# 36 row maxima of the first attention group moved into the projection stage

## The chip, the cores and the metric

The kernel runs on one core of a Trainium2 chip. The metric is device time in microseconds of one execution; lower is better. A core has TensorE (PE, matrix products and transposes), VectorE (DVE), ScalarE (ACT) and GpSimd (POOL), which run their own instruction streams and meet only at semaphores. SyncE (SP) does no arithmetic here: it waits on semaphores and issues the DMA transfers.

## The reference

The program is a two-layer language-model tower over 2 batches of 1024 tokens, 256 channels, float32. The part that matters here is the attention of layer 1:

```
q, k, v = W x of the layer-normed rows          (16 heads of 16 channels)
score   = q k^T / 4, above the diagonal -inf
attn    = softmax(score);  out = Wo (attn v)
```

Before it come the token embedding, layer 0's attention (squared softplus instead of softmax) and a mixture of experts; behind it an MLP with GELU.

## The kernel before

Stages run one after another, each in a block of its own: at a block's end all five engines meet, and none starts the next block earlier.

**The projection stage of layer 1** (`qkv_phase(1, ...)`, from line 437) works batch after batch. A batch has NF = 8 units of q and k: unit u is 128 channels by 512 tokens, made by six matrix products (`products`, line 942), as float32 is split in a high and a low part. Each unit is then cut into three bfloat16 parts in a ring of four buffers (`splits`): ScalarE takes the high part (L504), VectorE the remainder (`remainders`, L463), GpSimd the middle and the low part (L488, L490). SyncE stores the three parts to the DRAM scratch `qk_parts` (L571). ScalarE may refill a buffer only when the store of four units earlier has landed (`qk_out`). In batch 0 the eight v tiles are made between the q and k units; in batch 1 all eight q and k units come first, then the eight v tiles (six products each, copied out by ScalarE at L510). q and k units use banks 4 and 5 of `ps`, v tiles banks 6 and 7, the transposes ahead of them (`ln_tensor`, L214) banks 0 to 3.

**Operands of attention** (`load_stack`, L595): the 16 heads of a batch make four groups of four heads, so there are NG = 8 groups. A group's operands, `stacks[:, i]`, are 12 transfers of 16 partitions and 128 KB each, read back from the scratch. `stacks` has three slots. Group 0's loads (batch 0) are issued between the stores of batch 1, one and a half per unit after a wait on the stores of batch 0 and the first of batch 1.

**The attention stage** (`softmax_attention`, from line 1363) needs each score row's maximum first. `MAXES` lists 48 pieces of a group: for n = 0 to 3, for each of four heads j, the query tiles t = n and t = 7 - n, with the keys in pieces of up to 512. That is three pieces for each n and head, with 1152 score columns together. For each piece TensorE computes scores (L1422, and a mask product of 128 columns at L1425 where the piece meets the diagonal) in one of three banks, and VectorE reduces them (`reduce_max`, L1489) into `mx1` or `mx2`. Then `join` (L1493) takes the larger of both, TensorE transposes the result (L1431), VectorE negates it and cuts it into three bfloat16 parts (L1502 to L1509), and `send_maxima` on SyncE writes them by three small DMAs of 8 KB into three extra rows of `stacks` (L1396), where the score product of the softmax adds them. Only then can the main loop's step 0 begin: its first instruction on TensorE (L616) waits for `m_out`. From group 1 on, the maxima of the next group are taken inside the loop.

At the start of the attention stage SyncE first issues the 24 loads of groups 1 and 2, then waits for `ones_done` (a GpSimd memset of the extra rows, L1532), then for the maxima of group 0, and sends them. All these transfers are issued on the one queue of SyncE.

The order of the work is written out by hand; nothing is planned by costs.

Of the kernel before, what the change touches and what calls it, by code (L numbers as in the profile page):

```python
# [12 lines left out]
AX = mybir.AxisListType  # L13

P = 128
# [5 lines left out]
def lm_tower(nc, ids, W0, w1_tok, wqkv0, wproj0, bproj0, router_w, router_b, expert_w, expert_b,  # L21
# [75 lines left out]
    with ExitStack() as ctx:  # L97
# [14 lines left out]
        def sb(name, shape, dt=F32, scope=ctx):  # L112
            return scope.enter_context(nc.sbuf_tensor(name, shape, dt))
# [28 lines left out]
        sd = sb("sd", [P, NT])  # L142
        rsd = sb("rsd", [P, NT])
        gap = sb("gap", [P, 4, NT])

        xn_all = sb("xn_all", [P, NT, D])
        wq_hl = [sb(f"wq_hl{n}", [P, KC, 3 * D], F32R) for n in range(2)]
# [18 lines left out]
        def reach(n):  # L166

            return 1 + (max(n, 0) if isinstance(n, int) else n)
# [264 lines left out]
        def row_moments(dve, t):  # L433
            dve.wait_ge(comb_done, 1 + 2 * (t + 1))
            nc.vector.bn_stats(stats[:, t, :], h[:, t, :]).then_inc(st_done, 1)

        def qkv_phase(layer, v_all, stacks):
            with ExitStack() as scope:
                x_hl = [sb(f"qkv_x{layer}{n}", [P, KC, NT * P], F32R, scope=scope) for n in range(2)]
# [15 lines left out]
                @block.vector  # L455
                def _(dve):
                    def remainders(b, units=range(NF)):
                        m = b + m0
                        for u in units:

                            dve.wait_ge(qk_hi, 1 + NF * m + u + 1)
                            dve.wait_ge(qk_lo, reach(NF * m + u - 3))
                            nc.vector.scalar_tensor_tensor(rest[:, u % 4, :], ps[:, 4 + u % 2, :], factor(u),  # L463
                                                           splits[:, u % 4, 0, :], ALU.mult,
                                                           ALU.subtract).then_inc(qk_r, 1)
                    ln_low_parts(dve, n0, x_hl, 0)
                    if layer == 0:
                        remainders(0)
                    else:
                        for u in range(NF):  # L470
                            remainders(0, [u])
                            add_rows(dve, TB + u, rows_back)
                            if u >= 1:
                                row_moments(dve, TB + u - 1)
                        row_moments(dve, NT - 1)
                        ln_moments(dve, n0 + 1, 1)
                        ln_rows(dve, n0 + 1, 1)
                    ln_low_parts(dve, n0 + 1, x_hl, 1)
                    remainders(1)

                @block.gpsimd
                def _(pool):
# [43 lines left out]
                @block.tensor  # L526
                def _(pe):
                    def qk(b, units=range(NF)):
                        m = m0 + b
                        pe.wait_ge(xlo_done, 1 + 4 * (m + 1))  # L530
                        for u in units:
                            qk, f, c = u // 4, u // 2 % 2, u % 2

                            pe.wait_ge(qk_r, 1 + max(NF * m + u - 1, 0))
                            products(ps[:, 4 + u % 2, :],
                                     lambda x, k: w_hl[x][:, k, qk * D + f * P:qk * D + (f + 1) * P],
                                     lambda x, k: x_hl[x][:, k, b * T + c * 512:b * T + (c + 1) * 512],
                                     KC).then_inc(qk_ps, 1)

                    def v(b, tiles=range(TB)):  # L540
                        for t in tiles:

                            pe.wait_ge(v_done, 1 + max(TB * (m0 + b) + t - 1, 0))
                            products(ps[:, 6 + t % 2, 0:D],
                                     lambda x, k: x_hl[x][:, k, b * T + t * P:b * T + (t + 1) * P],
                                     lambda x, k: w_hl[x][:, k, 2 * D:3 * D], KC).then_inc(v_ps, 1)
                    ln_tensor(pe, n0, normed(0))
                    pe.wait_ge(wq_lo, 1 + layer + 1)
                    if layer == 0:
                        qk(0)  # L550
                        ln_tensor(pe, n0 + 1, normed(1))
                        v(0)
                    else:
                        for u in range(NF):
                            qk(0, [u])
                            v(0, [u])
                        ln_tensor(pe, n0 + 1, normed(1))
                    qk(1)
                    v(1)

                @block.sync
                def _(sp):
                    if layer:
                        load_rows_back(sp, 1, rows_back)
                    for b in range(B):
                        m = m0 + b
                        for u in range(NF):
                            qk, f, c = u // 4, u // 2 % 2, u % 2
                            sp.wait_ge(qk_lo, 1 + NF * m + u + 1)
                            dst = scratch[layer, qk, :, b * D + f * P:b * D + (f + 1) * P, c * 512:(c + 1) * 512]  # L570
                            sp.dma_start(dst.rearrange("r p t -> p r t"),  # L571
                                         splits[:, u % 4, :, :]).then_inc(qk_out[u % 4], 16)
                            if b == 0:
                                continue

                            if u == 0:
                                for x in range(4):
                                    sp.wait_ge(qk_out[x], 1 + 16 * (NF // 4 * m + (1 if x == 0 else 0)))
                            load_stack(sp, layer, 0, 0, stacks, STACK_ROWS[2 * u:2 * u + 2])
                    for x in range(4):  # L580
                        sp.wait_ge(qk_out[x], 1 + 16 * NF // 4 * (m + 1))

# [8 lines left out]
        def load_stack(sp, layer, it, i, stacks, rows_=STACK_ROWS):  # L591

            for qk, r, part in rows_:
                src = scratch[layer, qk, part, bass.ds(it * CW, CW), :]
                sp.dma_start(stacks[r * HD:(r + 1) * HD, i, qk, :, :],  # L595
                             src.rearrange("(j d) t -> d j t", d=HD)).then_inc(stack_in[layer][i], 16)
# [767 lines left out]
        def softmax_attention(v_all, stacks, attn):  # L1364
# [8 lines left out]
            with ExitStack() as scope:  # L1373
# [2 lines left out]
                oT = sb("oT1", [P, 512], scope=scope)  # L1376
                dsum = sb("dsum1", [P, 4, 4], scope=scope)
                rden = sb("rden1", [P, 4, 4], scope=scope)
                mx1 = sb("mx1", [P, 4, TB], scope=scope)
                mx2 = sb("mx2", [P, 4, TB], scope=scope)  # L1380
                m_rest = sb("m_rest", [4 * TB, P], scope=scope)
                m_parts = sb("m_parts", [4 * TB, 3, P], BF16, scope=scope)
                block = scope.enter_context(nc.Block())
# [27 lines left out]
                def _(pe):  # L1411
                    def maxes(n, i, units):
                        for w in units:
                            j, t, k0, keys = MAXES[w]
                            diag = k0 + keys == (t + 1) * P
                            if w == 0 and not (isinstance(n, int) and n == 0):

                                pe.wait_ge(m_step, 1 + 4 * (n - 1) + 2)

                            pe.wait_ge(am_done, reach(NM * n + w - 2))  # L1420
                            bank = MAX_BANKS[w % 3]
                            scores = nc.tensor.matmul(ps[:, bank, 0:keys], stacks[0:KR, i, 0, j, t * P:(t + 1) * P],  # L1422
                                                      stacks[0:KR, i, 1, j, k0:k0 + keys], start=True, stop=not diag)
                            if diag:
                                scores = nc.tensor.matmul(ps[:, bank, keys - P:keys], identb[:], mask_qk[:],  # L1425
                                                          start=False, stop=True)
                            scores.then_inc(am_ps, 1)

                    def max_rows(n):
                        pe.wait_ge(am_all, 1 + n + 1)  # L1430
                        nc.tensor.transpose(ps[0:4 * TB, MAX_BANKS[0], 0:P], mx1[:].rearrange("p j t -> p (j t)"),  # L1431
                                            ident[:]).then_inc(mT_ps, 1)
                    pe.wait_ge(stack_in[1][0], 1 + 16 * 12)
                    maxes(0, 0, range(NM))
                    max_rows(0)

                    def step(it, rnd, i, s):
# [42 lines left out]
                def _(dve):  # L1480
                    def maxes(n, units):
                        for w in units:
                            j, t, k0, keys = MAXES[w]
                            dve.wait_ge(am_ps, 1 + NM * n + w + 1)
                            if w == 0:

                                dve.wait_ge(mT_ps, 1 + n)
                            dst = (mx2 if k0 else mx1)[:, j, t:t + 1]
                            nc.vector.reduce_max(dst, ps[:, MAX_BANKS[w % 3], 0:keys], AX.X).then_inc(am_done, 1)  # L1489
# [6 lines left out]
                    def parts(n):  # L1496
# [11 lines left out]
                        dve.wait_ge(m_step, 1 + 4 * n + 3)  # L1508
                        nc.vector.tensor_tensor(m_parts[:, 2, :], m_rest[:], m_parts[:, 1, :],  # L1509
                                                ALU.subtract).then_inc(m_step, 1)  # L1510
                    maxes(0, range(NM))
                    join(0)
                    parts(0)

# [248 lines left out]
```

## Time and profile before

| | us |
|---|---|
| timed runs: median of 3 (lowest, highest) | 1150.16 (1146.83, 1151.38) |
| the profiled execution's own time | 1139.5 |
| its span, first to last instruction | 1137.8 |
| PE busy | 890.9 (78%) |
| DVE busy | 816.3 (72%) |
| ACT busy | 648.6 (57%) |
| POOL busy | 502.2 (44%) |

The shares of busy time are means over stages with different limits. The stage around the change is a small part of the span: batch 1 of the projection lies at 709 to 732 us, the first group's maxima at 733 to 756 us, and the main loop of the attention begins at 761 us. In rows of the trace L942 is line 942 of the kernel, x12 is a count of instructions, `a<-b` is output and input, and what stands in brackets is the idle time of the engine ahead of the row and who ended it. SPq is SyncE's instruction stream; its time is that of issuing, not of the transfer. PEclk is the granted TensorE clock as a share of 2.4 GHz, so 0.50 is 1.2 GHz.

### The profile page before, as it was taken

The page shows a single profiled execution, that of the slowest core. Times are in us where ns is not written, and L with a number is a line of the kernel's source. Part 1 is how long each engine was busy: PE and PEld are TensorE (multiplying, and loading weights), DVE is VectorE, ACT ScalarE, POOL GpSimd, SP SyncE. Part 2 cuts the span into 40 slices and gives each one's busy share as a digit, 9 for nine tenths or more (in the row PEclk, how much of TensorE's full clock was granted, in tenths as well). Part 3 has the DMA queues.
Part 4 walks back from the last instruction along what each step waited for, and adds up shares of the span by engine and source line. Part 5 has one row for each costly group of instructions (what it writes and reads, how often), then busy time and mean ns, then how long its engine had stood idle before and what let it go on. Part 6 is the DMA issues. An engine that isn't in the chain of part 4 may idle for free. (4 is left out here: it accounts for less than half of the span.)

```text
span 1137.8 us, 17589 instructions
## 1 busy us (share of the span) xinstructions
PE 890.9 (78%) x5479; PEld 499.2 (44%) x5479; DVE 816.3 (72%) x1458; ACT 648.6 (57%) x851; POOL 502.2 (44%) x419
## 2 busy tenths in 40 slices
PE   5978676666776776773999917779999899988698
PEld 4766222222222222472666616534444344436597
DVE  0842999999999999465777758478777677724744
ACT  2543898988988989421333213315555555574574
POOL 5245888888888887603566405720000000000400
PEclk9999678788777778785999969959999999999799
DMA  6335740340440000056222244760444213000001
GB/s 207 117 107 183 99 56 14 43 56 0 55 55 0 0 1 1 1 201 243 70 88 86 70 135 139 198 80 2 57 57 57 40 20 56 2 2 1 1 24 52
DMA packets 46314, 76.19 MB, mean 67 GB/s; under 512 B 7648, under 2 KB 28384, under 8 KB 45856
## 3 DMA queue, kind: packets, MB, share of 16 engines
q1 hardware_dynamic: 41216, 60.80, 24.3%
q0 software_dynamic: 5024, 14.42, 4.1%
q8 instruction: 44, 0.72, 0.3%
q14 instruction: 30, 0.25, 0.1%
HBM read 53.11 MB, written 21.89 MB: 66 GB/s over the span
## 5 line engine op out<-in xcount | busy, mean ns | idle before, releaser
L616 PE MATMUL ps<-stacks 96*128 96x512 bf16 (+7 forms) x768 | 222.0, 367 | 113.2 <-DVE soft_probs L799 98.7
L825 POOL TENSOR_TENSOR soft_probs<-soft_probs 128x1024 f32<-128x1024 f32 x144 | 272.5, 1895 | 53.8 <-DVE soft_probs L799 53.0
L1489 DVE TENSOR_REDUCE mx<-ps 128x1 f32<-128x512 f32 (+3 forms) x384 | 183.8, 546 | 61.1 <-PE ps L1425 53.0
L1472 ACT ACTIVATE probs<-ps 128x1024 f32<-128x1024 f32 (+2 forms) x160 | 148.2, 938 | 122.1 <-PE ps L620 93.8
L789 DVE TENSOR_SCALAR xn_all<-ps 128x1024 f32<-128x1024 f32 x144 | 174.0, 1209 | 17.5 <-PE ps L620 14.6
L616 PEld LDWEIGHTS ps<-stacks 96*128 96x128 bf16 (+1 forms) x768 | 74.0, 105 | 251.2 <-DVE soft_probs L799 183.2
L799 DVE TENSOR_TENSOR soft_probs<-ps,xn_all 128x1024 f32<-128x1024 f32 x144 | 175.6, 1220 | 7.1 <-ACT xn_all L773 6.1
L771 ACT ACTIVATE xn_all<-xn_all 128x1024 f32<-128x1024 f32 x144 | 152.0, 1055 | 31.6 <-DVE xn_all L789 27.7
L773 ACT ACTIVATE xn_all<-xn_all 128x1024 f32<-128x1024 f32 x144 | 152.2, 1057 | 4.6
L1422 PE MATMUL ps<-stacks 96*128 96x512 bf16 (+3 forms) x384 | 115.7, 352 | 16.8 <-DVE mx L1489 11.5
L645 PE MATMUL ps<-soft_probs,vg 128*32 128x512 f32 (+3 forms) x768 | 108.8, 665 | 14.3 <-ACT oT L653 9.7
L620 PE MATMUL ps<-mask_kq,identb 128*128 128x128 bf16 x512 | 106.1, 238 | 0.0
L606 POOL COPY xn_all<-v_attn 128x512 f32<-128x512 f32 x8 | 4.8, 614 | 198.4 <-PE ps L645 198.4
L1297 PE MATMUL ps<-ew,ffn_xT 128*128 x156 | 75.0, 604 | 0.6 <-DVE ffn_xT L1161 0.3
L1422 PEld LDWEIGHTS ps<-stacks 96*128 96x128 bf16 x384 | 36.9, 99 | 82.6 <-DVE mx L1489 64.7
L645 PE MATMUL ps<-probs,xn_all 128*32 128x512 f32 (+3 forms) x768 | 71.7, 492 | 0.0
L1597 POOL TENSOR_TENSOR h<-h,b_sb 128x256 f32 x16 | 13.4, 877 | 111.0 <-POOLq L850 108.4
L1225 ACT ACTIVATE ffn_xT<-ffn_xT 128x256 f32<-128x256 f32 x39 | 16.3, 418 | 80.5 <-DVE ffn_xT L1161 80.5
L942 PE MATMUL ps<-qkv_x,wq_hl 128*128 128x512 f32 x192 | 52.3, 418 | 10.4 <-DVE rest L463 5.3
L1425 PE MATMUL ps<-mask_qk,identb 128*128 128x128 bf16 x256 | 56.6, 232 | 0.0
L1056 POOL DMA_INDIRECT y_rows<-xn_all,sidx x39 | 38.5, 987 | 41.0 <-DVE xn_all L1183 40.7
L488 POOL CAST splits<-rest 128x512 bf16<-128x512 f32 x32 | 21.1, 658 | 80.2 <-DVE rest L463 80.1
(197 smaller groups left out, 1423.6 us busy)
## 6 DMA issues: line engine op xcount, KB each, us to landing
stacks<-qk_parts SPq DMA_DIRECT2D x192, 128.0 KB, 5.8
qk_parts<-splits SPq DMA_DIRECT2D x32, 384.0 KB, 2.8
ew<-in_expert_w SPq DMA_DIRECT2D x8, 768.0 KB, 10.9
eb<-in_expert_b SPq DMA_DIRECT2D x1, 3072.0 KB, 21.1
raw_w<-in_w SPq DMA_DIRECT2D x2, 1024.0 KB, 9.1
x_rows<-xn_all SPq DMA_DIRECT2D x2, 1024.0 KB, 10.0
ffn_xT<-y_rows SPq DMA_DIRECT2D x8, 256.0 KB, 4.1
stacks<-y_rows SPq DMA_DIRECT2D x8, 256.0 KB, 4.5
```

Of the source, the lines that this page charges most:

```text
L616: last = nc.tensor.matmul(ps[:, first_bank + bank, col:col + cols], stack[0:rows_, 1, j, i * P:(i + 1) * P], stack[0:rows_, 0, j, q0:q0 + ...
L620: last = nc.tensor.matmul(ps[:, first_bank + bank, col:col + P], identb[:], mask_kq[:], start=False, stop=True)
L645: last = nc.tensor.matmul(ps[32 * j:32 * j + 32, bank, 512 - cols:512], vg[:, i, j, :], prob(u)[:, half, col:col + cols], start=(i == 0), ...
L771: nc.scalar.activation(x, x, ACT.Exp).then_inc(e_done, 1)
L773: nc.scalar.activation(x, x, ACT.Ln, bias=1.0).then_inc(ln_done, 1)
L789: nc.vector.tensor_scalar(units.filled(soft[:, ring(i, s)], s), sc(i, s), CAP, None, ALU.min).then_inc(cap_done, 1)
L799: nc.vector.tensor_tensor(pr, sc(i, v), x, ALU.max).then_inc(mx_done, 1)
L825: nc.gpsimd.tensor_tensor(pr, pr, pr, ALU.mult).then_inc(sq_done, 1)
L1297: last = nc.tensor.matmul(ps[:, s % 2, :], sx[:, s % 2, k, :], ew[:, bass.ds(e, 1), k * 512:(k + 1) * 512], start=(k == 0), stop=(k == KC ...
L1422: scores = nc.tensor.matmul(ps[:, bank, 0:keys], stacks[0:KR, i, 0, j, t * P:(t + 1) * P], stacks[0:KR, i, 1, j, k0:k0 + keys], start=True ...
L1472: nc.scalar.activation(units.filled(probs[:, s % NP], s), units.filled(ps[:, 2 * (s % 2):2 * (s % 2) + 2, :], s), ACT.Exp).then_inc(p_done, 1)
L1489: nc.vector.reduce_max(dst, ps[:, MAX_BANKS[w % 3], 0:keys], AX.X).then_inc(am_done, 1)
```

## The change

The 48 pieces of group 0 are divided: the first 36 (n = 0 to 2) are taken in batch 1 of layer 1's projection stage, the last 12 (n = 3) stay in the attention stage. After each of the q and k units 2 to 7 two pieces follow, and after each of the eight v tiles three, on TensorE (`pe_maxes`) and on VectorE (`dve_maxes`), in banks 0 to 2. The first of them waits on TensorE for group 0's operands. So that these are there, SyncE in layer 1 issues all 12 loads of group 0 after the stores of batch 0 have landed and ahead of every store of batch 1, no longer between the stores of batch 1. `mx1` and `mx2` are allocated for the whole program. Layer 0 is as before.

```diff
--- before.py
+++ after.py
@@ -142,6 +142,7 @@
         sd = sb("sd", [P, NT])
         rsd = sb("rsd", [P, NT])
         gap = sb("gap", [P, 4, NT])
+        mx1, mx2 = (sb(f"mx{n}", [P, 4, TB]) for n in (1, 2))
 
         xn_all = sb("xn_all", [P, NT, D])
         wq_hl = [sb(f"wq_hl{n}", [P, KC, 3 * D], F32R) for n in range(2)]
@@ -433,6 +434,38 @@
         def row_moments(dve, t):
             dve.wait_ge(comb_done, 1 + 2 * (t + 1))
             nc.vector.bn_stats(stats[:, t, :], h[:, t, :]).then_inc(st_done, 1)
+
+        FROM, AT_QK, AT_V = 2, 2, 3
+
+        def first_maxes(n):
+            if n < NF - FROM:
+                return range(AT_QK * n, AT_QK * (n + 1))
+            at = AT_QK * (NF - FROM) + AT_V * (n - NF + FROM)
+            return range(at, at + AT_V)
+
+        FIRST = AT_QK * (NF - FROM) + AT_V * TB
+
+        def pe_maxes(pe, stacks, units):
+
+            for w in units:
+                j, t, k0, keys = MAXES[w]
+                diag = k0 + keys == (t + 1) * P
+                if w == 0:
+                    pe.wait_ge(stack_in[1][0], 1 + 16 * 12)
+                pe.wait_ge(am_done, reach(w - 2))
+                scores = nc.tensor.matmul(ps[:, w % 3, 0:keys], stacks[0:KR, 0, 0, j, t * P:(t + 1) * P],
+                                          stacks[0:KR, 0, 1, j, k0:k0 + keys], start=True, stop=not diag)
+                if diag:
+                    scores = nc.tensor.matmul(ps[:, w % 3, keys - P:keys], identb[:], mask_qk[:],
+                                              start=False, stop=True)
+                scores.then_inc(am_ps, 1)
+
+        def dve_maxes(dve, units):
+            for w in units:
+                j, t, k0, keys = MAXES[w]
+                dve.wait_ge(am_ps, 1 + w + 1)
+                nc.vector.reduce_max((mx2 if k0 else mx1)[:, j, t:t + 1], ps[:, w % 3, 0:keys],
+                                     AX.X).then_inc(am_done, 1)
 
         def qkv_phase(layer, v_all, stacks):
             with ExitStack() as scope:
@@ -476,7 +509,15 @@
                         ln_moments(dve, n0 + 1, 1)
                         ln_rows(dve, n0 + 1, 1)
                     ln_low_parts(dve, n0 + 1, x_hl, 1)
-                    remainders(1)
+                    if layer == 0:
+                        remainders(1)
+                    else:
+                        for u in range(NF):
+                            remainders(1, [u])
+                            if u >= FROM:
+                                dve_maxes(dve, first_maxes(u - FROM))
+                        for t in range(TB):
+                            dve_maxes(dve, first_maxes(NF - FROM + t))
 
                 @block.gpsimd
                 def _(pool):
@@ -555,8 +596,17 @@
                             qk(0, [u])
                             v(0, [u])
                         ln_tensor(pe, n0 + 1, normed(1))
-                    qk(1)
-                    v(1)
+                    if layer == 0:
+                        qk(1)
+                        v(1)
+                    else:
+                        for u in range(NF):
+                            qk(1, [u])
+                            if u >= FROM:
+                                pe_maxes(pe, stacks, first_maxes(u - FROM))
+                        for t in range(TB):
+                            v(1, [t])
+                            pe_maxes(pe, stacks, first_maxes(NF - FROM + t))
 
                 @block.sync
                 def _(sp):
@@ -570,13 +620,17 @@
                             dst = scratch[layer, qk, :, b * D + f * P:b * D + (f + 1) * P, c * 512:(c + 1) * 512]
                             sp.dma_start(dst.rearrange("r p t -> p r t"),
                                          splits[:, u % 4, :, :]).then_inc(qk_out[u % 4], 16)
-                            if b == 0:
+                            if b == 0 or layer:
                                 continue
 
                             if u == 0:
                                 for x in range(4):
                                     sp.wait_ge(qk_out[x], 1 + 16 * (NF // 4 * m + (1 if x == 0 else 0)))
                             load_stack(sp, layer, 0, 0, stacks, STACK_ROWS[2 * u:2 * u + 2])
+                        if b == 0 and layer:
+                            for x in range(4):
+                                sp.wait_ge(qk_out[x], 1 + 16 * NF // 4 * (m + 1))
+                            load_stack(sp, layer, 0, 0, stacks)
                     for x in range(4):
                         sp.wait_ge(qk_out[x], 1 + 16 * NF // 4 * (m + 1))
 
@@ -1376,8 +1430,6 @@
                 oT = sb("oT1", [P, 512], scope=scope)
                 dsum = sb("dsum1", [P, 4, 4], scope=scope)
                 rden = sb("rden1", [P, 4, 4], scope=scope)
-                mx1 = sb("mx1", [P, 4, TB], scope=scope)
-                mx2 = sb("mx2", [P, 4, TB], scope=scope)
                 m_rest = sb("m_rest", [4 * TB, P], scope=scope)
                 m_parts = sb("m_parts", [4 * TB, 3, P], BF16, scope=scope)
                 block = scope.enter_context(nc.Block())
@@ -1430,8 +1482,7 @@
                         pe.wait_ge(am_all, 1 + n + 1)
                         nc.tensor.transpose(ps[0:4 * TB, MAX_BANKS[0], 0:P], mx1[:].rearrange("p j t -> p (j t)"),
                                             ident[:]).then_inc(mT_ps, 1)
-                    pe.wait_ge(stack_in[1][0], 1 + 16 * 12)
-                    maxes(0, 0, range(NM))
+                    maxes(0, 0, range(FIRST, NM))
                     max_rows(0)
 
                     def step(it, rnd, i, s):
@@ -1508,7 +1559,7 @@
                         dve.wait_ge(m_step, 1 + 4 * n + 3)
                         nc.vector.tensor_tensor(m_parts[:, 2, :], m_rest[:], m_parts[:, 1, :],
                                                 ALU.subtract).then_inc(m_step, 1)
-                    maxes(0, range(NM))
+                    maxes(0, range(FIRST, NM))
                     join(0)
                     parts(0)
```

## Rows read from the trace of the kernel before

**Rows 1.** Two stretches: PE, PEld, DVE, ACT, POOL busy; granted clock, DMA share, GB/s.

```profile
709.00:732.50 23.50, 18.42 (x96) 14.49 (x96) 5.76 (x9) 7.64 (x17) 14.04 (x17) 1.00 0.64 201
732.50:756.00 23.50, 21.25 (x80) 7.19 (x80) 22.96 (x49) 1.28 (x1) 14.91 (x6) 0.55 1.03 133
```

**Rows 2.** Timeline, start of attention to the loop: start us, length, engine, line, what.

```profile
732.44 10.33 POOL L1532 MEMSET stacks<- 3x12288 bf16 x1 [3.21 <-POOLq L438]
732.45 11.10 SPq L595 DMA_DIRECT2D stacks<-qk_parts  x24
732.94 22.93 DVE L1489 TENSOR_REDUCE mx<-ps 128x1 f32<-128x128 f32 x48 [5.63 <-PE ps L1425]
...
748.98 6.90 DVE L1489 TENSOR_REDUCE mx<-ps 128x1 f32<-128x512 f32 x14
...
757.44 0.28 DVE L1509 TENSOR_TENSOR m_parts<-m_rest,m_parts 32x128 bf16<-32x128 f32 x1
757.80 1.89 SPq L1396 DMA_DIRECT2D stacks<-m_parts  x3
...
761.01 0.61 PE L616 MATMUL ps<-stacks 99*128 99x512 bf16 x1 [4.48 <-DMA stacks<-m_parts]
```

**Rows 3.** The last two of the 24 loads: issue and landing.

```profile
L595 SPq DMA_DIRECT2D stacks<-qk_parts x2: 426/426/426, 742.6 to 743.1; - x2
DMA to landing us min/median/max: 14.7/14.8/14.9
```

**Rows 4.** A 4 KB transfer early in the program, issued behind weight loads.

```profile
L259 SPq DMA_DIRECT2D rb_sb<-in_router_b x1: 795/795/795, 22.2 to 22.2; - x1
DMA to landing us min/median/max: 17.2/17.2/17.2
```

**Rows 5.** Batch 0's last store, and a later burst of 12 loads with its last two.

```profile
L571 SPq DMA_DIRECT2D qk_parts<-splits x1: 359/359/359, 702.1 to 702.1; - x1
DMA to landing us min/median/max: 2.5/2.5/2.5
...
796.36 5.48 SPq L595 DMA_DIRECT2D stacks<-qk_parts  x12
...
L595 SPq DMA_DIRECT2D stacks<-qk_parts x2: 425/426/426, 800.9 to 801.4; - x2
DMA to landing us min/median/max: 8.0/8.2/8.4
```

**Rows 6.** Timeline of batch 1's units and v tiles.

```profile
709.28 10.87 PE L942 MATMUL ps<-qkv_x,wq_hl 128*128 128x512 f32 x42 [1.41 <-DVE qkv_x L205]
711.61 0.69 DVE L463 SCALAR_TENSOR_TENSOR rest<-ps,splits 128x512 f32<-128x512 f32 x1 [2.38 <-ACT splits L504]
712.36 0.61 POOL L488 CAST splits<-rest 128x512 bf16<-128x512 f32 x1 [10.30 <-DVE rest L463]
713.05 1.17 POOL L490 TENSOR_TENSOR splits<-rest,splits 128x512 bf16<-128x512 f32 x1
721.48 0.60 ACT L504 ACTIVATE splits<-ps 128x512 bf16<-128x512 f32 x1 [3.76 <-DMA qk_parts<-splits]
722.85 1.66 PE L942 MATMUL ps<-qkv_x,wq_hl 128*128 128x512 f32 x6 [2.71 <-DVE rest L463]
731.54 0.38 ACT L510 ACTIVATE v_attn<-ps 128x256 f32<-128x256 f32 x1 [0.33 <-PE ps L942]
```

**Rows 7.** Layer 0's batch 1, a unit after an idle TensorE, then its v tiles.

```profile
100.42 2.93 PE L942 MATMUL ps<-qkv_x,wq_hl 128*128 128x512 f32 x6 [2.58 <-DVE rest L463]
103.14 6.10 PE L942 MATMUL ps<-wq_hl,qkv_x 128*128 128x256 f32 x48
```

**Rows 8.** Granted clock in single microseconds.

```profile
705.00:706.00 1.00, 1.00 (x6) 1.00 (x6) 0.53 (x2) 0.55 (x1) 0.00 (x0) 0.50 0.07 16
...
722.00:723.00 1.00, 0.15 (x1) 0.15 (x2) 0.69 (x1) 0.07 (x1) 0.14 (x1) 1.00 1.09 349
...
100.00:101.00 1.00, 0.58 (x1) 0.50 (x2) 0.36 (x1) 0.00 (x0) 0.57 (x1) 0.53 1.10 376
```

## What the change was predicted to do

> **What bounds the kernel now.** I read the stretches first, then the timeline from the start of the attention stage to the first step of its loop, then the landing times of SyncE's transfers. From 732.5 to 756 us VectorE is busy for 22.96 of 23.5 us and TensorE's clock stands mostly at its 1.2 GHz level: the 48 reductions run end to end and set the pace [rows 1]. In the same stretch the DMA engines are busy all the time too (share 1.03) at 133 GB/s [rows 1]. That is the fact to hold on to: two things run side by side for 23 us, the reductions and the 24 loads of groups 1 and 2, and both must be over before the loop begins. The reductions end at 755.9, the parts of the maxima at 757.7, their three small DMAs are issued from 757.80, and TensorE's first score product of the loop starts at 761.01, released by them [rows 2]. The last of the 24 loads is issued at 743.1 and lands 14.9 us later, at 758.0 [rows 3]. So the three small transfers went out when the queue had just run empty. Call X the start of the attention stage: before, X = 732.44, the loads are in at X + 25.6, and the loop starts at X + 28.6. The loop and all behind it take 1137.8 - 761.0 = 376.8 us, which the change leaves alone.
>
> **The change part by part.**
>
> *Removed from the attention stage: 36 reductions with their products.* The 48 reductions take 22.93 us and the last 14 of them 6.90 [rows 2]. The last 12 are without one piece of 384 and one of 256 columns, about 0.95 us by share of columns, so they take 6.0, and the first 36 take 17.0 (12 threes at 1.42 us). If the reductions were all that the loop waits for, it would start 17 us after X less than before.
>
> *What is late next.* With 12 pieces left VectorE is done at X + 0.5 + 6.0 and the parts at X + 8.3 (755.9 to 757.7 took 1.8). But SyncE sends the maxima only after the memset (10.33 us) and after it has issued 24 loads, which takes 11.10 us [rows 2]: at X + 11.1. At that time the loads are issued but not landed; the last lands at X + 25.6 [rows 3]. The three DMAs stand on the same queue behind them. What a small transfer does there, this trace shows once: 4 KB issued at 22.2 us behind the weight loads landed after 17.2 us [rows 4], where the maxima, sent on an empty queue, let TensorE go 3.2 us after their issue [rows 2]. So I take them to land behind the last load: at least X + 25.6, at most 1.9 + 1.3 us later (as on an empty queue, three issued 0.6 apart); I take X + 26.0, nearer the low end, as small descriptors behind a full queue need no new start. The loop then begins at X + 26.0 instead of X + 28.6. All that the move can give is 2.6 us, and this only if X stays.
>
> The Trainium skill, DMA: Bandwidth & Descriptors, section Queues, rings and completion order, says that a queue's descriptors are consumed in ring order on each DMA engine, but that completion is not first in, first out per issuing engine, since a DMA may run on fewer than 16 engines. By the first half the small transfers wait for the loads, by the second one could overtake where its engines have less to do; the 4 KB transfer of this trace did not.
>
> *Added ahead of X: the wait for group 0's operands.* Batch 0's last store is issued at 702.1 and lands after 2.5 us [rows 5], so the 12 loads are issued from 704.7 on. A burst of 12 loads on an idle queue was issued from 796.36 to 801.4 and its last landed after 8.4 us, at 809.8: 13.4 us from the first issue [rows 5]. The operands are in at 704.7 + 13.4 = 718.1 (if the twelfth lands as in the burst of 24, some 15.2 us after the first issue, 719.9). TensorE has finished unit 2 about 713.8 (its units start 709.28 and about 1.5 apart [rows 6]) and then stands at the first piece for 4.3 us. Queued behind it are units 3 to 7 and all v tiles, and ScalarE, VectorE and GpSimd run dry in turn. Batch 1's first stores, issued about 714.3, queue behind the loads as well, but ScalarE wants their buffers only for unit 4, after 720.
>
> *The clock.* After an idle time of 3.9 us ahead of 704.3 TensorE had 1.2 GHz, after 2.6 us ahead of 100.42 too, after 2.7 us ahead of 722.85 it kept 2.4 [rows 8]. A unit took 2.93 us at the low and 1.66 at the high level [rows 6, 7]. I count one unit at the low level, +1.3 us; bounds 0 and the case of a clock that stays low, which is a rival below.
>
> *Added ahead of X: 36 pieces.* From 718.1: the first two pieces' products 0.7, unit 3 starts at 718.8; its remainder starts 2.3 us after a unit's first product (709.28 to 711.61 [rows 6]), plus 1.3, at 722.4. From there a unit costs the longest of: GpSimd 0.61 + 1.17 = 1.8, VectorE 0.69 + two reductions of 0.48 = 1.65, TensorE at most 1.55 (seven units in 10.87, with waits for VectorE in it [rows 6]) + two pieces at 0.23 (1408 columns for three pieces, masks among them, at a v tile's rate, 1536 columns in 0.76 [rows 7]), 2.0. I take 1.8, since TensorE's waits fall under the pieces (at 2.0 the sum is 0.8 more), so unit 7's remainder starts at 722.4 + 4 x 1.8 = 729.6. Remainder and two reductions (0.7 and 1.2, both pieces of 512 or near) end at 731.5. Then 24 reductions at 17.0 / 36 each, 11.3 us, end at 742.8. TensorE hides beneath them: a v tile is 6.10 / 8 = 0.76 us at full clock [rows 7] and three pieces 0.7, against 1.42. Before, the stage's last copy on ScalarE ended at 731.92 and the next began at 732.44 [rows 2, 6], so X = 742.8 + 0.5 = 743.3.
>
> *Given back in the same stretch.* ScalarE's waits for stores that stood between loads (3.76 us ahead of 721.48, and two more of 1.7 and 1.6 [rows 6]) go, since the loads are out of the way. That is in the sum already: without pieces units 5 to 7 would now be 1.8 apart. The larger bank and SBUF use of `mx1` and `mx2` costs nothing.
>
> *The sum.* X moves from 732.44 to 743.3, +10.9. The loop starts at 743.3 + 26.0 = 769.3 instead of 761.0, +8.3. The profiled execution's own time is 1139.5 (span 1137.8 and 1.7 around it), so 1147.8 for its like; the median of the runs shown, 1150.16, lies 10.7 above it, and I add the difference there: 1158.5.
>
> **The rivals.**
>
> *A small cost.* The stage grows by the least it can: operands in at 718.1, no low clock, VectorE end to end for 17.0 of pieces and 5 x 0.69 of remainders, first product to first reduction 0.4: 718.1 + 0.4 + 17.0 + 3.45 + 0.5 = X 739.5. With the maxima right behind the loads, X + 25.8, the loop starts at 765.3, +4.3: 1154.5. For it: VectorE did run end to end where its work was queued [rows 1]. Against: each remainder needs its unit through TensorE and ScalarE first.
>
> *Faster: the small DMAs are not held by the loads.* If they land as on an empty queue, the loop starts 3.2 us after their issue at X + 11.1, at X + 14.3; group 1's operands, needed after the first unit, are in about X + 15.2. With X = 743.3 that is 757.6, -3.4: 1146.8; with X = 739.5 it is -7.2. It decides wherever the maxima pass more than 8.3 us of the loads' queue. For it: nothing shows the maxima themselves behind a burst, in this trace they always went out on a queue that was empty. Against: the 4 KB transfer [rows 4], and loads whose landing grows with their place in the burst, to 14.9 us [rows 3].
>
> *The clock stays low.* If TensorE has 1.2 GHz through the v tiles, a tile costs 2 x 0.76 and its pieces 2 x 0.7, 2.9 against 1.42 us, eight times: +12, the loop +20: 1170. For it: the clock fell among the reductions alone [rows 1]. Against: there TensorE had only pieces to do; with tiles or units between them it has work for nearly all of the time, as at 709 to 732 with clock 1.00 [rows 1].
>
> That the change doesn't do what it says I rule out: the 36 pieces are written into the batch 1 code, and their waits can be met.
>
> **How the numbers follow.** The forecast of +8.3 has 0.64, its own range 1155 to 1162; the small cost 0.17; the faster rival 0.10; the low clock 0.09. I predict 1158.5. With the forecast and the small cost 0.81 is held: from 1151, which is the small cost less 3 for the spread of the medians (runs shown differ by up to 4.6), to 1164. One can tell about 0.5%, 5.8 us, from no change on this kernel: slower by more is nearly all of the forecast and the low clock, 0.70; within it the small cost, a shallow forecast and most of the faster rival, 0.25; faster by more is the rest, 0.05.
>
> **What would show it.** In the trace of the changed kernel: reductions from about 718.5 in the projection stage and a wait of TensorE of some 4 us for a DMA ahead of them; the memset, which marks X, near 743; SyncE sends the maxima at X + 11, and they land 13 to 15 us after their issue rather than 1.9; VectorE idle from X + 8 to X + 26; the loop's first product near 769; 376.8 us from there to the end. I am wrong if the maxima land within some 3 us of their issue, if X is under 739 or over 746, or if the part behind the loop's start changes by more than 2 us.

## The result, and the profile after

The kernel after takes 1154.83 us (median of 7 runs, 1152.67 to 1158.38), the one before 1147.76 in the same number (1142.88 to 1151.38; the four runs added since the prediction lowered its median by 2.4). The ratio is 1.0067, 95% interval 1.0044 to 1.0090: slower by 7.7 us, where +8.3 was forecast. The profiled execution after took 1155.74, its span is 1153.9.

Profiled executions of one kernel differ ahead of the change too: batch 1's first product (call it t1) starts at 709.28 before and at 715.23 after, though ahead of it only the issue of group 0's loads is new, and between 710 and 719 in the experiments. So traces are compared from t1 on; times below as "t1 + ..." do this. X is again the start of the attention stage.

Kernel after, timeline of the stretch (start us, length, engine, line, what, idle time and who ended it):

```profile
710.57 5.48 SPq L649 DMA_DIRECT2D stacks<-qk_parts  x12
715.23 4.81 PE L996 MATMUL ps<-qkv_x,wq_hl 128*128 128x512 f32 x18 [1.41 <-DVE qkv_x L206]
723.75 0.23 PE L456 MATMUL ps<-stacks 96*128 96x128 bf16 x1 [3.72 <-DMA stacks<-qk_parts]
723.93 3.12 PE L996 MATMUL ps<-qkv_x,wq_hl 128*128 128x512 f32 x6
727.72 0.69 DVE L496 SCALAR_TENSOR_TENSOR rest<-ps,splits 128x512 f32<-128x512 f32 x1 [2.50 <-ACT splits L545]
735.36 0.69 DVE L496 SCALAR_TENSOR_TENSOR rest<-ps,splits 128x512 f32<-128x512 f32 x1 [0.36 <-ACT splits L545]
735.96 12.98 DVE L467 TENSOR_REDUCE mx<-ps 128x1 f32<-128x512 f32 x26
749.22 10.33 POOL L1583 MEMSET stacks<- 3x12288 bf16 x1 [11.26 <-POOLq L471]
749.23 11.10 SPq L649 DMA_DIRECT2D stacks<-qk_parts  x24
749.73 5.88 DVE L1540 TENSOR_REDUCE mx<-ps 128x1 f32<-128x512 f32 x12 [0.79 <-PE ps L1477]
756.93 2.70 DVE L1558 CAST m_parts<-m_rest 32x128 bf16<-32x128 f32 x1
760.44 1.89 SPq L1448 DMA_DIRECT2D stacks<-m_parts  x3
775.88 0.61 PE L670 MATMUL ps<-stacks 99*128 99x512 bf16 x1 [19.61 <-DMA stacks<-m_parts]
```

Kernel after, landing of the last loads and of the three small DMAs of the maxima:

```profile
L649 SPq DMA_DIRECT2D stacks<-qk_parts x2: 426/426/426, 759.4 to 759.9; - x2
DMA to landing us min/median/max: 15.0/15.1/15.3
...
L1448 SPq DMA_DIRECT2D stacks<-m_parts x3: 584/593/625, 760.4 to 761.7; - x3
DMA to landing us min/median/max: 14.1/14.4/14.8
```

Against [rows 2]: the stage's reductions shrink from 22.93 to 5.88 us, and TensorE's wait for the maxima grows from 4.48 to 19.61. Against [rows 3] and the last row of [rows 2]: the maxima are on their way at X + 11.2 instead of X + 25.4, but need 14.1 to 14.8 us to land; before, the first product followed 3.2 us behind their issue. They land at 775.8, behind the last load at 775.2. The loop starts at X + 26.7 (before X + 28.6), while X moved from t1 + 23.2 to t1 + 34.0. The sum at t1 + 60.6 against t1 + 51.7 is +8.9.

The granted clock around the wait for the operands, kernel after (stretch, length, PE, PEld, DVE, ACT, POOL busy, PEclk, DMA share, GB/s):

```profile
723.00:724.00 1.00, 0.25 (x4) 0.25 (x4) 0.00 (x0) 0.00 (x0) 0.76 (x1) 0.94 1.08 376
724.00:725.00 1.00, 1.00 (x4) 0.82 (x3) 0.77 (x2) 0.00 (x0) 0.00 (x0) 0.50 0.85 299
```

### The profile page after: what moved, and what is told of

It reads as the page before. It is cut to its first block and busy times, and to the rows that moved or that the text cites. A ratio compares the mean times of both kernels' runs of the same rounds, so it can differ in the third digit from the quotient of the medians.

```text
span 1153.9 us, 17595 instructions
## 1 busy us (share of the span) xinstructions
PE 892.0 (77%) x5479; PEld 504.2 (44%) x5479; DVE 820.3 (71%) x1458; ACT 648.8 (56%) x851; POOL 502.7 (44%) x419
## 5 line engine op out<-in xcount | busy, mean ns | idle before, releaser
L670 PE MATMUL ps<-stacks 96*128 96x512 bf16 (+7 forms) x768 | 226.4, 372 | 125.9 <-DVE soft_probs L853 95.8
L1540 DVE TENSOR_REDUCE mx<-ps 128x1 f32<-128x512 f32 (+3 forms) x348 | 167.1, 549 | 70.9 <-PE ps L1477 62.3
L1474 PE MATMUL ps<-stacks 96*128 96x512 bf16 (+3 forms) x348 | 101.3, 342 | 15.8 <-DVE mx L1540 10.2
L674 PE MATMUL ps<-mask_kq,identb 128*128 128x128 bf16 x512 | 108.7, 243 | 0.0
L1474 PEld LDWEIGHTS ps<-stacks 96*128 96x128 bf16 x348 | 33.4, 99 | 70.3 <-DVE mx L1540 52.1
L674 PEld LDWEIGHTS ps<-mask_kq,identb 128*128 128x128 bf16 x512 | 56.1, 110 | 2.0
```

The source lines that it names most:

```text
L670: last = nc.tensor.matmul(ps[:, first_bank + bank, col:col + cols], stack[0:rows_, 1, j, i * P:(i + 1) * P], stack[0:rows_, 0, j, q0:q0 + ...
L674: last = nc.tensor.matmul(ps[:, first_bank + bank, col:col + P], identb[:], mask_kq[:], start=False, stop=True)
```

## The experiments

Landmarks of all kernels, from one profiled execution each, and the timed ratio to the kernel before:

| | X | loop starts | loop against before | ratio (95%) |
|---|---|---|---|---|
| before | t1 + 23.2 | t1 + 51.7 | | 1 |
| after | 34.0 | 60.6 | +8.9 | 1.0067 (1.0044 to 1.0090) |
| e1_send_first | 34.6 | 48.6 | -3.1 | 0.9980 (0.9958 to 1.0002) |
| e2_own_queue | 34.2 | 59.8 | +8.1 | 1.0072 (1.0043 to 1.0101) |
| e3_loads_only | 20.7 | 49.3 | -2.4 | 0.9998 (0.9978 to 1.0018) |
| e4_later_pieces | 30.8 | 56.0 | +4.3 | 1.0055 (1.0035 to 1.0074) |
| e5_free_queue | 36.1 | 47.6 | -4.2 | 0.9925 (0.9895 to 0.9955) |
| e6_best | 30.8 | 42.4 | -9.3 | 0.9915 (0.9881 to 0.9948) |
| e8_no_memset | 34.2 | 49.2 | -2.5 | 0.9954 (0.9928 to 0.9980) |
| e7_gpsimd_queue | 36.4 | 61.1 | +9.4 | 1.0044 (1.0018 to 1.0070) |
| e9_no_pieces | 29.7 | 58.7 | +7.0 | 1.0034 (1.0006 to 1.0061) |
| e10_all_pieces | 42.1 | 48.4 | -3.3 | 0.9946 (0.9912 to 0.9980) |
| e11_memset_back | 26.5 | 55.5 | +3.8 | 1.0006 (0.9988 to 1.0023) |

0.1% is 1.15 us. A ratio is formed from all runs and can lie 0.15% beside the quotient of two medians. The kernels after, e1, e2 and e7 have the same code up to X, and their X lies from 34.0 to 36.4; after and e4 have the same code from X to the loop, and it starts 26.7 and 25.3 us after X. So the landmarks of single executions tell about 2.5 us apart, ratios about 3. Where the two disagree by some 3 us or more (e5, e7, e8, e9, e10, e11), one execution stands against many.

**Theory: the loads in flight hold the maxima. Rival: something else does.**

```diff
-                    for it in range(1, 3):
-                        load_stack(sp, 1, it, it, stacks)
+                    load_stack(sp, 1, 1, 1, stacks)
                     sp.wait_ge(ones_done, 1 + 1)
                     send_maxima(0, 0)
+                    load_stack(sp, 1, 2, 2, stacks)
```

> The changed kernel, but SyncE issues only group 1's 12 loads ahead of the maxima of group 0 and group 2's 12 loads behind them. Queue theory (the three small DMAs wait for every load issued ahead of them on SyncE's queue): the last of 12 loads lands about X + 13.4 (X is the start of the attention stage), the memset and the parts of the maxima are done about X + 10.7, the maxima land about X + 14 and the loop starts near X + 14.4 instead of X + 26.7. That is 12 us less than the changed kernel, about 1142.5, 4 us under the kernel before (ratio near 0.996). Rival (the maxima are late for another cause, such as the memset, the parts or the rows themselves, and not for the loads ahead of them): the loop still starts near X + 26, ratio near 1.007 as for the changed kernel.

Timeline and landing, with 12 loads ahead instead of 24:

```profile
751.75 10.33 POOL L1583 MEMSET stacks<- 3x12288 bf16 x1 [11.24 <-POOLq L471]
762.56 1.89 SPq L1448 DMA_DIRECT2D stacks<-m_parts  x3
765.77 0.61 PE L670 MATMUL ps<-stacks 99*128 99x512 bf16 x1 [6.97 <-DMA stacks<-m_parts]
...
DMA to landing us min/median/max: 1.9/2.2/2.6
```

The maxima are issued at X + 10.8 (X + 11.2 in the kernel after), but land in 2 us instead of 14, and the loop starts 12 us earlier against t1. The theory held.

**Is it their place in the queue?** The three small DMAs from another engine's queue:

```diff
                 def _(act):
+                    act.wait_ge(ones_done, 1 + 1)
+                    act.wait_ge(m_step, 1 + 4)
+                    for x in range(3):
+                        act.dma_start(...).then_inc(m_out, 16)
...
-                    sp.wait_ge(ones_done, 1 + 1)
-                    send_maxima(0, 0)
```

> The changed kernel, but the three small DMAs of group 0's maxima are issued by ScalarE on its own queue; all 24 loads stay ahead of them in time on SyncE's queue. Order theory (they wait since they stand behind the loads in one queue): issued about X + 10.8 on a queue of their own they land within some 2 to 5 us, the loop starts about X + 14 to X + 16, 11 us less than the changed kernel, ratio near 0.997. Rival (the DMA engines are full with loads, whichever queue a transfer is on): they land 13 to 15 us after their issue as before, loop at X + 26, ratio near 1.007.

```profile
762.41 1.89 ACTq L1517 DMA_DIRECT2D stacks<-m_parts  x3
777.18 0.61 PE L670 MATMUL ps<-stacks 99*128 99x512 bf16 x1 [18.52 <-DMA stacks<-m_parts]
...
DMA to landing us min/median/max: 13.0/13.1/13.4
```

No gain: 13 us to land from a queue of their own. Then from GpSimd's, with SyncE passing the semaphore on:

> The changed kernel, but the three small DMAs of group 0's maxima are issued by GpSimd (a software queue) instead of SyncE; all 24 loads are issued ahead of them on SyncE's queue. If the transfers of the loads fill the DMA engines whichever queue another transfer comes from, the maxima land about X + 25 again, ratio near 1.007. If only hardware-issued queues share the backlog, they land within some 5 us, loop about X + 16, ratio near 0.998.

```profile
L1587 POOL DMA_DIRECT2D stacks<-m_parts x3: 533/545/581, 766.4 to 767.5; - x3
DMA to landing us min/median/max: 11.9/12.2/12.2
```

12 us, with the last load landing at 765.7 + 14.6 = 780.3 and the maxima at 767.5 + 12.2 = 779.7. The loop starts at X + 25.6 with ScalarE's queue and at X + 24.8 with GpSimd's, against X + 26.7 in the kernel after. That is no sure gain: e4 (below) sends the maxima on SyncE's queue behind the same 24 loads, as the kernel after does, and its landing and loop are those of ScalarE's queue:

```profile
L1448 SPq DMA_DIRECT2D stacks<-m_parts x3: 584/592/625, 755.4 to 756.7; - x3
DMA to landing us min/median/max: 12.7/12.9/13.4
```

What holds them is common to all three queues. The DMA engines are busy all that time (share 1.02 from 751.6 to 777 in the run with ScalarE's queue). Whether the 8 KB themselves are late, or only the semaphore increments behind them, no run here tells. The Trainium skill, DMA: Bandwidth & Descriptors, section Queues, rings and completion order, says that an engine takes turns between the queues it has work for, packet by packet, and that a semaphore's increment lands only after every earlier write of that engine, across its queues. By the first alone the maxima would have passed much of the loads, which the 13 and 12 us speak against. The second holds an increment behind what its engine wrote before it; whether that reaches over 12 us of loads, no run here shows, so this cause stays open.

**Loads or memset?** In the run with 12 loads ahead (e1) the memset too ended just before the maxima went out. Here it is moved out of the attention stage, all else as there.

```diff
+                    if layer:            # GpSimd, end of its projection work
+                        pool.wait_ge(qk_lo, 1 + NF * (m0 + B))
+                        nc.gpsimd.memset(stacks[KR:KR + 3, :, 1, :, :], 1.0).then_inc(ones_done, 1)
...
-                    nc.gpsimd.memset(stacks[KR:KR + 3, :, 1, :, :], 1.0).then_inc(ones_done, 1)
```

> As the kernel with group 2's loads behind the maxima (group 1's 12 loads still go out at the start of the attention stage, ahead of them), and the memset is made in the projection stage. It tells apart what holds the maxima there: if the 12 loads in flight, the maxima are sent about X + 8.4 and land only when the loads are in, loop at X + 13.5 to 14, ratio as there (0.998); if the memset (SyncE waits for it, and VectorE's third step on the parts took 2.70 instead of 0.21 us until it ended), the loop starts at X + 11.6, ratio near 0.996.

```profile
759.21 1.89 SPq L1451 DMA_DIRECT2D stacks<-m_parts  x3
765.90 0.61 PE L673 MATMUL ps<-stacks 99*128 99x512 bf16 x1 [7.97 <-DMA stacks<-m_parts]
...
DMA to landing us min/median/max: 5.3/5.4/5.6
```

The maxima go out at X + 8.3, 2.5 us sooner, and take 3.2 us longer to land. So with 12 loads ahead these hold them: the loop starts at X + 15.0 (X + 14.0 with the memset there), not at X + 11.6. The last load lands at 755.9 + 8.5 = 764.4, X + 13.5; why the maxima come 1.4 us behind it, more than was expected, stays open. The timed ratio, lower than e1's by 0.26%, doesn't separate the two.

**What lengthened the projection stage?** First the early loads alone, with all 48 maxima where they were:

```diff
-                            if b == 0:
+                            if b == 0 or layer:
                                 continue
...
+                        if b == 0 and layer:
+                            for x in range(4):
+                                sp.wait_ge(qk_out[x], 1 + 16 * NF // 4 * (m + 1))
+                            load_stack(sp, layer, 0, 0, stacks)
```

> The kernel before with one part of the change alone: in layer 1 SyncE issues group 0's 12 loads ahead of batch 1's stores; all 48 maxima stay in the attention stage. Theory: ScalarE's waits for stores go, units are 1.8 us apart, the attention stage starts 1.5 to 3 us earlier, and as the loop starts at X + 28.6 set by VectorE's reductions, the kernel gains as much: ratio 0.997 to 0.999. Rival (the early loads are themselves what lengthens the projection stage, since batch 1's first stores queue behind them): the stage starts as late as before or up to 3 us later, ratio 1.000 to 1.003.

```profile
724.45 0.60 ACT L504 ACTIVATE splits<-ps 128x512 bf16<-128x512 f32 x1 [2.29 <-DMA qk_parts<-splits]
736.14 10.33 POOL L1536 MEMSET stacks<- 3x12288 bf16 x1 [3.04 <-POOLq L438]
764.73 0.61 PE L620 MATMUL ps<-stacks 99*128 99x512 bf16 x1 [4.49 <-DMA stacks<-m_parts]
```

In this one trace the stage is 2.5 us shorter and the loop follows at X + 28.6, as theory had it; the timing can't tell it from no change. ScalarE's waits for stores fall from 3.76, 1.75 and 1.56 us to 2.29 and 0.36; they do not go. Then the first piece later:

```diff
-        FROM, AT_QK, AT_V = 2, 2, 3
+        FROM, AT_QK, AT_V = 4, 3, 3
```

> The changed kernel, with 36 pieces as there, but the first only behind unit 4 (three pieces behind each of units 4 to 7 and each v tile), so that group 0's operands have landed by then. Theory (TensorE's stand of 4 us and the unit at the low clock behind it are part of the 10.8 us by which the attention stage starts later): the stand is under 1 us, VectorE runs end to end, the attention stage starts about 4 us earlier and the loop too, as it stays at X + 26.7: ratio near 1.003. Rival (VectorE's 17 us of reductions and their order set the length, the stand is hidden): ratio stays near 1.007.

```profile
721.79 0.23 PE L456 MATMUL ps<-stacks 96*128 96x128 bf16 x1 [0.44 <-DMA stacks<-qk_parts]
744.23 10.33 POOL L1583 MEMSET stacks<- 3x12288 bf16 x1 [11.46 <-POOLq L471]
```

TensorE's wait falls from 3.72 to 0.44 us, the following unit takes 1.64 instead of 3.12, and X comes at t1 + 30.8 instead of 34.0. Timed, it gained about 1.4 us of the 4 expected, within what intervals of 2 us allow: the trace shows the stand, the timing doesn't settle its size.

Read together, the landmarks, each from one execution, give the parts of the 10.8 us: the early loads moved X from t1 + 23.2 to 20.7, the 36 pieces from there to 30.8, their start behind unit 2 to 34.0. The 17 us of reductions thus lengthen the stage by 10.1, as VectorE had idle time there ([rows 1]: 5.76 of 23.5 us busy). From X the loop gained only 1.9, since the loads hold the maxima: 10.8 - 1.9 = 8.9.

**A version that beats both.** Group 1's loads behind batch 1's last store, the memset at the end of GpSimd's projection work, group 2's loads behind the maxima:

```diff
+                    if layer:                          # SyncE, behind the last store
+                        load_stack(sp, layer, 1, 1, stacks)
...
-                    for it in range(1, 3):             # SyncE, attention stage
-                        load_stack(sp, 1, it, it, stacks)
                     sp.wait_ge(ones_done, 1 + 1)
                     send_maxima(0, 0)
+                    load_stack(sp, 1, 2, 2, stacks)
```

> The changed kernel (36 pieces behind units 2 to 7 and the v tiles), with three moves: group 1's 12 loads are issued in the projection stage behind batch 1's last store, the memset of the extra rows is made by GpSimd at the end of its work there, and group 2's loads are issued behind the maxima of group 0. Backlog theory (what held the maxima were the loads in flight, whichever queue they are on): the maxima meet an idle DMA path at X + 8.3, the loop starts at X + 11.6, with X 34 us behind batch 1's first product: 45.7 against 51.7 before, 6 us less, ratio near 0.995. Rival (the next wait, such as group 1's operands or the values of attention, which GpSimd prepares, takes the place): loop not before X + 14, ratio as for the run with group 2's loads behind the maxima, 0.998.

```profile
719.72 0.29 PE L456 MATMUL ps<-stacks 96*128 96x128 bf16 x1 [4.60 <-DMA stacks<-qk_parts]
719.98 3.12 PE L1001 MATMUL ps<-qkv_x,wq_hl 128*128 128x512 f32 x6
723.63 2.66 PE L1001 MATMUL ps<-qkv_x,wq_hl 128*128 128x512 f32 x6
```

The loop starts at X + 11.5 as expected. X lies 2 us later than in the kernel after: the wait was 4.60 us, not 3.72, and two units, not one, ran at 1.2 GHz behind it (3.12 and 2.66 us). The moves are not the cause: e7, whose code up to X is that of the kernel after, shows the same (4.87 us, then 3.12 and 2.65; X at t1 + 36.4). With the pieces behind units 4 to 7:

> As the kernel with the three moves, but the 36 pieces lie behind units 4 to 7 and the v tiles, three each. The attention stage starts 3 us earlier (30.8 against 34 us behind batch 1's first product in the runs so far), and with the loop at X + 11.6 it starts 42.4 us behind that product against 51.7 before: 9 us less, ratio near 0.992. Rival (the start of the loop is set by something that does not move with X): no better than with the pieces behind unit 2, 0.995.

```profile
715.42 7.90 PE L1001 MATMUL ps<-qkv_x,wq_hl 128*128 128x512 f32 x30 [1.41 <-DVE qkv_x L206]
734.88 10.33 POOL L535 MEMSET stacks<- 3x12288 bf16 x1
735.25 5.78 SPq L654 DMA_DIRECT2D stacks<-qk_parts  x12
746.27 2.66 POOL L659 MEMSET xn_all<- 128x3072 f32 x1 [1.06 <-POOLq L471]
753.99 0.21 DVE L1561 CAST m_parts<-m_rest 32x128 bf16<-32x128 f32 x1
754.60 1.89 SPq L1453 DMA_DIRECT2D stacks<-m_parts  x3
757.82 0.61 PE L675 MATMUL ps<-stacks 99*128 99x512 bf16 x1 [4.49 <-DMA stacks<-m_parts]
```

Loop at t1 + 42.4, the number expected; medians 1135.31 us against 1146.91, ratio 0.9915. This is the fastest kernel here, though its timing can't be told from e5's.

**Do the pieces matter in it?**

> As the best kernel so far (group 0's loads early, group 1's behind the last store, memset in the projection stage, group 2's loads behind the maxima), but all 48 pieces stay in the attention stage. It shows what moving the pieces is worth once the DMA path is free. Theory: the attention stage starts 20.7 us behind batch 1's first product as with the early loads alone, VectorE's 23 us and the parts set the loop at X + 28.6, 49.3 behind that product against 42.4 with the pieces moved: ratio near 0.998, 7 us above the best. Rival (the gain of the best kernel came from the moved loads and memset, not from the pieces): ratio near 0.992.

Neither: 1.0034. Both forecasts were missed, as the control changed a second thing. With no pieces to cover it, the memset (736.26 to 746.6) became the last work of the projection stage and set X to t1 + 29.7. So it was put back:

> As the kernel without moved pieces (all 48 in the attention stage), but with the memset back at the start of the attention stage too, as in that run the memset, then the last work of the projection stage, ended it 29.7 us behind batch 1's first product instead of 20.7. So of the best kernel only the moves of the loads are left. Theory: attention stage at 20.7, loop at X + 28.6, 49.3 behind batch 1's first product against 51.7 before and 42.4 in the best kernel: ratio 0.997 to 0.999, and so the moved pieces are worth 7 us once the DMA path is free. Rival (the moved loads alone carry the gain of the best kernel): ratio near 0.992.

X is now t1 + 26.5, since SyncE must issue the 12 loads (736.15, 5.81 us) before the block can end; both moves cost stage time unless pieces cover them. Both controls say that the moved loads and memset alone gain nothing (1.0034, 1.0006). What the pieces are worth is read against the early loads alone, where the maxima also met an empty queue: t1 + 49.3 against 42.4, 6.9 us (timed 0.9998 against 0.9915).

> As the best kernel so far, but all 48 pieces lie in the projection stage, four behind each of units 4 to 7 and each v tile. Theory (VectorE's 23 us of reductions are now the longest chain wherever they lie, and only the block's end between them goes): the loop starts about 0.5 to 1 us earlier, which a timing can't tell from the best kernel, ratio near 0.991. Rival (four pieces at once let TensorE or the units fall behind, as there are three banks): the stage grows by more than it saves, ratio 0.993 or above.

```profile
729.10 0.23 PE L456 MATMUL ps<-stacks 96*128 96x128 bf16 x1 [1.81 <-DVE mx L467]
732.05 0.69 DVE L496 SCALAR_TENSOR_TENSOR rest<-ps,splits 128x512 f32<-128x512 f32 x1 [1.62 <-ACT splits L548]
733.49 3.07 PE L1001 MATMUL ps<-qkv_x,wq_hl 128*128 128x512 f32 x6
```

The rival held in the trace; the timed 0.9946 agrees with it, though its interval overlaps the best kernel's. X is 11.2 us later than in the best kernel for 12 more pieces, whose reductions are 6.0 us. VectorE waited 1.62, 2.50 and 1.23 us for the units behind four pieces, against at most 0.62 behind three. Part of that is the clock: TensorE stood 1.81 us for a bank that VectorE had yet to reduce, and from 730 to 737 us the granted clock was 0.50 to 0.57, with units of 2.19 and 3.07 us instead of 1.63. How the 11.2 - 6.0 = 5.2 us divide, no run here shows.

## Why the prediction was right, point by point

- *Operands in at 704.7 + 13.4.* First load 710.57, last landed 715.6 + 8.1 = 723.7: 13.1 us. TensorE waited 3.72 us (4.3 predicted).
- *One unit at the low clock.* 3.12 us as the row has it, 2.92 to the next product's start (2.93 predicted), granted clock 0.50. The working read the idle time ahead of 704.3 as 3.9 us; the trace has 5.03. The count of one unit doesn't hang on it, but one was in part luck: with the same code two ran low in e7.
- *Unit 3's remainder at t1 + 13.1, then 1.8 us for each unit.* At t1 + 12.5, then (735.36 - 727.72) / 4 = 1.91; unit 7's at t1 + 20.1 (20.3 predicted). The two errors cancel.
- *Reductions end t1 + 33.5, X = t1 + 34.0.* 735.96 + 12.98 = t1 + 33.7, X = t1 + 34.0. TensorE stayed beneath them and its clock came back: the rival of a low clock did not come, nor did the small cost, as VectorE waited for four of the last five units through TensorE and ScalarE (2.50, 0.54, 0.33 and 0.36 us).
- *X is wrong if over 746.* It is 749.22 on the clock of its own trace, since t1 came 5.95 us later than in the trace before; taken from t1 it is 743.3.
- *ScalarE's waits for stores go: missed in part.* With the early loads alone 2.65 of 7.07 us were left (e3). In the kernel after ScalarE waited for no store, as TensorE's stand came first.
- *Maxima sent at X + 11.1, behind loads in at X + 25.6, loop at X + 26.0.* Sent at X + 11.2, loads in at X + 26.0, loop at X + 26.7. The burst took 0.4 us longer and the small ones landed 0.6 behind it. That small descriptors need no new start behind a full queue, no run shows. In e4 the loop started at X + 25.3.
- *Parts done at X + 8.3: missed.* They were done at X + 10.7, as one step of VectorE took 2.70 us, below. It cost nothing here, since SyncE's own issuing lasted until X + 11.1.
- *"They stand on the same queue behind them": the reason missed.* The number held, but on queues of their own they landed as late (13.0 to 13.4 and 11.9 to 12.2 us, against 12.7 to 14.8 on SyncE's): what holds them is not their place in one queue but what all three queues share. The 4 KB transfer of [rows 4] could not tell a queue from a backlog of the DMA engines, as both were there.
- *The rest unchanged at 376.8 us.* 1153.9 - 775.88 = 378.0. 1.2 us more; its cause stays open.

The sum of the two landmarks, +8.9 in one execution, lies beside +7.7 by the ratio and +8.3 on record. The time itself, 1154.83, is 3.7 under the 1158.5 on record, 2.4 of it the lower median of the kernel before; it lies 0.2 under the forecast's own range and next to the 1154.5 of the small cost. On the lower median the forecast is 1156.1 and the small cost 1152.1, and the timing alone hardly parts them. The traces do: the loop is 8.9 us later (8.1 and 9.4 in e2 and e7), not 4.3.

## What to carry to other kernels

Before work is moved ahead of a stage, ask what else ends last there: here 24 loads ran beside the reductions and ended with them, so taking three quarters of the reductions away could give at most 2.6 us, and the move itself cost 10.8. Issue a small transfer on which a stage hangs ahead of the bulk loads; another queue did not help it here. And when such a move frees one chain, free the other with it, under the cover that the move creates: the same 36 pieces gave -0.75% with the loads and the memset out of the way, and -0.85% with the first of them behind unit 4.

## What the runs showed of the hardware

- Three small DMAs issued while some 15 us of loads were in flight landed 14.1 to 14.8 us later from SyncE's queue in one kernel and 12.7 to 13.4 in another, 13.0 to 13.4 from ScalarE's, 11.9 to 12.2 from GpSimd's, against 1.9 on an idle path.
- A cast of 32 x 128 values on VectorE took 2.70 us instead of 0.21 and ended at 759.63, when GpSimd's memset ended (749.22 + 10.33 = 759.55); with all pieces moved it took 1.51 and ended with another memset; with no memset beside it, 0.21. The Trainium skill, SBUF — State Buffer, section Who interferes with whom, says that a cast on VectorE in a mode that uses a second port and a GpSimd instruction exclude each other for the whole of the one that came first; the trace agrees.
- After TensorE's waits of 3.72, 4.00 and 4.44 us one unit was slow (3.12 us instead of 1.64, at 1.2 GHz in the kernel after), after 3.93 us one and a part (2.71 and 1.92), after 4.60 and 4.87 us two (3.12 and 2.66), after 0.20 and 0.44 us none. In e10 a wait of 1.81 us for a bank was followed by a granted clock of 0.50.
